# A graph attention kernel: the GAT node stage as one block in groups of four row blocks

**Profiler page.** One profiled execution on the slowest core, in us unless ns is written; L12 is line 12 of the kernel. 1 busy time (PEld: TensorE's weight loads), 2 busy tenths in 40 slices (PEclk: granted clock), 3 DMA queues, 4 the chain that ended last, 5 costly groups with the idle time before them and its releaser, 6 DMA issues. The chain is left out here.

```text
span 3494.0 us, 61295 instructions
## 1 busy us (share of the span) xinstructions
PE 2215.2 (63%) x18013; PEld 1959.9 (56%) x18014; DVE 2100.4 (60%) x5067; ACT 359.1 (10%) x901; POOL 1662.1 (48%) x1676
## 2 busy tenths in 40 slices
PE   4399999985999844183686432615554833665664
PEld 2299999974999733173575322514542423554542
DVE  4588888887333373074587740624568824677876
ACT  0111111111000011000000010000002711111101
POOL 0177777730000003777775027777750067777710
PEclk9699999985555565555555555757667955777887
DMA  1266666641222304264563023625542654665640
GB/s 32 84 189 187 184 185 186 186 119 47 76 78 75 92 1 131 58 188 115 163 178 112 33 66 88 167 71 151 153 108 78 261 160 140 191 181 175 181 139 19
DMA packets 268485, 439.16 MB, mean 126 GB/s; under 512 B 50324, under 2 KB 156546, under 8 KB 264610
## 3 DMA queue, kind: packets, MB, share of 16 engines
q1 hardware_dynamic: 201762, 271.75, 24.7%
q0 software_dynamic: 66560, 165.39, 18.6%
HBM read 329.19 MB, written 107.76 MB: 125 GB/s over the span
## 5 line engine op out<-in xcount | busy, mean ns | idle before, releaser
L985 POOL DMA_INDIRECT rows<-gat_table,idx_src x832 | 815.3, 980 | 514.1 <-POOLq L1677 261.1
L695 POOL DMA_INDIRECT rows<-rel_src_table,idx x416 | 435.4, 1047 | 299.3 <-DVE idx L1314 153.9
L935 DVE TENSOR_TENSOR acc<-acc,psum 128x136 f32 (+1 forms) x1248 | 369.9, 296 | 171.7 <-DVE acc L935 43.3
L913 PE MATMUL psum<-rows,wide_a 128*128 128x136 f32 x1664 | 367.0, 388 | 50.6 <-issue 26.2
L913 PEld LDWEIGHTS psum<-rows,wide_a 128*128 128x128 f32 x1664 | 318.5, 277 | 62.3 <-issue 35.7
L671 PE MATMUL psum<-weighted,onehot 128*128 128x128 f32 x832 | 322.1, 491 | 0.2 <-DVE weighted L633 0.2
L1137 POOL DMA_INDIRECT x_nodes<-typed_table,idx_typed x212 | 203.8, 961 | 214.9 <-DMA h_t_spill<-h_t 150.6
L1092 PE MATMUL psum<-dst_parts,onehot_t 128*128 x2496 | 252.8, 178 | 38.2 <-DVE onehot_t L707 19.7
L808 PE MATMUL psum<-ident,h_nodes 128*104 128x128 f32 (+3 forms) x80 | 20.4, 424 | 404.2 <-DVE h_nodes L1066 387.7
L571 DVE TENSOR_TENSOR onehot<-iota,dst_local 128x512 bf16<-128x512 f32 (+1 forms) x209 | 143.8, 688 | 210.6 <-PE psum L673 210.2
L1092 PEld LDWEIGHTS psum<-dst_parts,onehot_t 128*128 128x128 bf16 x2496 | 212.8, 105 | 92.0 <-issue 45.0
(11 more groups left out here) (377 smaller groups left out, 4213.7 us busy)
## 6 DMA issues: line engine op xcount, KB each, us to landing
wide_a<-hot_rows SPq DMA_DIRECT2D x208, 256.0 KB
stash<-values SPq DMA_DIRECT2D x104, 256.0 KB
values<-stash SPq DMA_DIRECT2D x104, 256.0 KB, 2.7
hot_rows<-wide_a SPq DMA_DIRECT2D x104, 256.0 KB
onehot_t<-hot_t_rows SPq DMA_DIRECT2D x208, 128.0 KB
typed_table<-ring SPq DMA_DIRECT2D x25, 1024.0 KB, 3.9
edge_row<-dst_rows SPq DMA_DIRECT2D x106, 128.0 KB
edge_row<-relation_rows SPq DMA_DIRECT2D x106, 128.0 KB
```

The costliest lines, as they stand in the source:

```text
L695: nc.gpsimd.indirect_dma_start(out=rows[:, g, u, :], out_offset=None, in_=table[:, :], in_offset=bass.IndirectOffsetOnAxis(ap=idx[:, g * G ...
L913: last = nc.tensor.matmul(f.stages[n % len(f.stages)][:, (u % 2) * f.width:(u % 2 + 1) * f.width], f.onehot[:, q % HOT_RING, u, :], f.valu ...
L935: nc.vector.tensor_tensor(c.acc[:, windows[u], :], c.acc[:, windows[u], :], f.stages[n % len(f.stages)][:, (u % 2) * f.width:(u % 2 + 1) * ...
L985: nc.gpsimd.indirect_dma_start(out=rows[:, q % GAT_RING, u, 0:GAT_ROW], out_offset=None, in_=table[:, :], in_offset=bass.IndirectOffsetOnA ...
```

**Timings so far.**

- time, median of 3: 3498.59 us (3497.7 to 3500.18)
- the profiled execution: time, span: 3495.78 us, 3494.0 us
- mean granted TensorE clock: 0.692 of full speed
- PE, DVE, ACT, POOL busy: 2215.2 (63%), 2100.4 (60%), 359.1 (10%), 1662.1 us (48%)

**Reference program.**

```python
edge_index = jnp.stack([src, dst])
h = jnp.maximum(_layernorm(x, axis=-1), 0.0)
x = x + _L0_gnn_ref(h, L0_gnn_z, ..., edge_index, edge_type_200)
h = jnp.maximum(_layernorm(x, axis=-1), 0.0)
x = x + _L1_gnn_ref(h, edge_index, L1_gnn_W, L1_gnn_att_src, L1_gnn_att_dst, ...)
h = jnp.maximum(_layernorm(x, axis=-1), 0.0)
x = x + _L2_gnn_ref(h, edge_index, edge_weight, L2_gnn_W, L2_gnn_a_src, L2_gnn_a_dst)
h = jnp.maximum(_layernorm(x, axis=-1), 0.0)
x = x + _L3_gnn_ref(h, node_type_8, src, dst, edge_type_8, ...)
return x

# the node part of layer 1 (layer 2: the same with W transposed)
h = (x @ W).reshape(n, H, C)                    # H = 4 heads of C = 32
a_src = jnp.einsum('nhc,hc->nh', h, att_src)
a_dst = jnp.einsum('nhc,hc->nh', h, att_dst)
# the edge part: logits a_src[src] + a_dst[dst], softmax by dst, sum of alpha * h[src]
```

**Modification.**

`gat_node_phase` becomes one block without barriers inside. The layer norm's sums come from `bn_stats`, one instruction a row block, in two parts of 13 and 12 row blocks, and ScalarE applies the norm and the ReLU, one activation a row block. TensorE transposes and projects groups of four row blocks as they become ready, VectorE copies the transposes out of PSUM, ScalarE and VectorE take turns in copying the projections out, and SyncE stores `gat_table` group by group. `scale_heads` becomes one instruction over all row blocks. `norm_state`, cut below, allocates the two small tensors and four semaphores of the norm.

```diff
--- before.py
+++ after.py
@@ -384,6 +384,56 @@
     chain(nc.vector.reciprocal(c.rstd[:], c.rstd[:]))
     chain(nc.vector.tensor_tensor(c.h[:], c.h[:], c.rstd[:].unsqueeze(2).to_broadcast(wide), ALU.mult))
     chain(nc.vector.tensor_single_scalar(c.h[:], c.h[:], 0.0, ALU.max))
+
+
+NORM_PARTS = ((0, 13), (13, WINDOWS))
+
+
+def norm_stats(nc, c, n, dve, chain, part):
+
+    w0, w1 = NORM_PARTS[part]
+    for w in range(w0, w1):
+        last = nc.vector.bn_stats(n.stats[:, w, :], c.x[:, w, :])
+    chain(last)
+    st = n.stats[:, w0:w1, :]
+    mean, rstd, shift = c.mean[:, w0:w1], c.rstd[:, w0:w1], n.shift[:, w0:w1]
+    nc.vector.tensor_tensor(mean, st[:, :, 1], st[:, :, 4], ALU.add)
+    nc.vector.tensor_tensor(rstd, st[:, :, 2], st[:, :, 5], ALU.add)
+    chain(nc.vector.tensor_tensor(shift, st[:, :, 1], st[:, :, 4], ALU.subtract))
+    nc.vector.tensor_single_scalar(mean, mean, 0.5, ALU.mult)
+    nc.vector.tensor_scalar(rstd, rstd, 1.0 / D, 1e-5, ALU.mult, ALU.add)
+    chain(nc.vector.scalar_tensor_tensor(shift, shift, 0.25, shift, ALU.mult, ALU.mult))
+    nc.vector.tensor_tensor(rstd, rstd, shift, ALU.add).then_inc(n.stats_ready, 1)
+    dve.wait_ge(n.root_ready, part + 1)
+    chain(nc.vector.reciprocal(rstd, rstd))
+    nc.vector.scalar_tensor_tensor(shift, mean, -1.0, rstd, ALU.mult, ALU.mult).then_inc(n.shift_ready, 1)
+
+
+def norm_scale(nc, c, n, act, part):
+
+    w0, w1 = NORM_PARTS[part]
+    act.wait_ge(n.stats_ready, part + 1)
+    nc.scalar.activation(c.rstd[:, w0:w1], c.rstd[:, w0:w1], ACT.Sqrt).then_inc(n.root_ready, 1)
+    act.wait_ge(n.shift_ready, part + 1)
+    for w in range(w0, w1):
+        nc.scalar.activation(c.h[:, w, :], c.x[:, w, :], ACT.Relu, bias=n.shift[:, w:w + 1],
+                             scale=c.rstd[:, w:w + 1]).then_inc(n.h_ready, 1)
+
+
...
@@ -1643,56 +1693,112 @@
 
 def gat_node_phase(nc, c, weights, transpose_weights, att_src, att_dst, rows, a_dst, parts):
 
+    width = D + 2 * H4
+    groups = [(w, min(w + 4, WINDOWS)) for w in range(0, WINDOWS, 4)]
     with ExitStack() as st:
-        normalise(nc, c)
...
-        transpose_windows(nc, c, c.h, c.h_t)
-        project(nc, c, w_use[:], D + 2 * H4, rows)
-        with semaphore(nc, c, "vec_done") as vec_done, semaphore(nc, c, "table_out") as table_out, nc.Block() as block:
-            @block.vector
-            def _(dve):
-                split_three(nc, Chain(dve, vec_done), a_dst, [parts[:, :, k * H4:(k + 1) * H4] for k in range(3)],
-                            c.wide_a[:, :, 0:H4])
-
-            @block.sync
-            def _(sp):
-                sp.dma_start(c.gat_table.rearrange("(w n) d -> n w d", n=P), rows[:, :, 0:GAT_ROW]).then_inc(table_out, 16)
-                sp.wait_ge(table_out, 16)
+        def sb(name, shape, dt=F32):
+            return st.enter_context(nc.sbuf_tensor(unique(c, name), shape, dt))
+
+        def sem(name):
+            return st.enter_context(semaphore(nc, c, name))
+
+        w_in, w_use = sb("w_in", [D, D]), sb("w_use", [D, width])
+        product, att = sb("product", [D, 2, D]), sb("att", [P, 2, D])
+        h_t = sb("h_t", [D, N_PAD])
+        n = norm_state(nc, c, st)
+        weights_in, w_turned, w_ready, vec_done = sem("weights_in"), sem("w_turned"), sem("w_ready"), sem("vec_done")
+        turned, h_t_ready, projected = sem("h_turned"), sem("h_t_ready"), sem("projected")
+        taken_act, taken_dve, table_out = sem("rows_taken_act"), sem("rows_taken_dve"), sem("table_out")
+        block = st.enter_context(nc.Block())
+        turn_banks, proj_banks = c.banks[1:3], c.banks[4:8]
+
+        def by_act(w):
+
+            return (w + 1) // 2
+
+        @block.sync
+        def _(sp):
+            sp.dma_start(w_in[:], weights).then_inc(weights_in, 16)
+            sp.dma_start(att[:, 0, :], att_src.partition_broadcast(P)).then_inc(weights_in, 16)
+            sp.dma_start(att[:, 1, :], att_dst.partition_broadcast(P)).then_inc(weights_in, 16)
+            for w0, w1 in groups:
+                sp.wait_ge(taken_act, by_act(w1))
+                if w1 - by_act(w1):
+                    sp.wait_ge(taken_dve, w1 - by_act(w1))
+                sp.dma_start(c.gat_table[w0 * P:w1 * P, :].rearrange("(w n) d -> n w d", n=P),
+                             rows[:, w0:w1, 0:GAT_ROW]).then_inc(table_out, 16)
+            sp.wait_ge(weights_in, 48)
+            sp.wait_ge(table_out, 16 * len(groups))
+
+        @block.tensor
+        def _(pe):
+            pe.wait_ge(weights_in, 48)
+            nc.tensor.transpose(c.banks[0][:, 0:D], w_in[:], c.ident[:]).then_inc(w_turned, 1)
+
+            def turn(g):
+                w0, w1 = groups[g]
+                pe.wait_ge(n.h_ready, w1)
+                if g >= 2:
+                    pe.wait_ge(h_t_ready, g - 1)
+                for w in range(w0, w1):
+                    last = nc.tensor.transpose(in_bank(turn_banks[g % 2], w - w0, P), c.h[:, w, :], c.ident[:])
+                last.then_inc(turned, 1)
+
+            turn(0)
+            pe.wait_ge(w_ready, 1)
+            for g, (w0, w1) in enumerate(groups):
+                if g + 1 < len(groups):
+                    turn(g + 1)
+                pe.wait_ge(h_t_ready, g + 1)
+                for w in range(w0, w1):
+                    if w >= 4:
+                        if w % 2:
+                            pe.wait_ge(taken_dve, (w - 4) // 2 + 1)
+                        else:
+                            pe.wait_ge(taken_act, (w - 4) // 2 + 1)
+                    nc.tensor.matmul(proj_banks[w % 4][:, 0:width], h_t[:, w * P:(w + 1) * P], w_use[:],
+                                     start=True, stop=True).then_inc(projected, 1)
+
+        @block.scalar
+        def _(act):
+            for part in range(len(NORM_PARTS)):
+                norm_scale(nc, c, n, act, part)
+            for w in range(0, WINDOWS, 2):
+                act.wait_ge(projected, w + 1)
+                nc.scalar.copy(rows[:, w, :], proj_banks[w % 4][:, 0:width]).then_inc(taken_act, 1)
+
+        @block.vector
+        def _(dve):
+            chain = Chain(dve, vec_done)
+            norm_stats(nc, c, n, dve, chain, 0)
+            dve.wait_ge(w_turned, 1)
+            chain(nc.vector.tensor_copy(w_use[:, 0:D], c.banks[0][:, 0:D] if transpose_weights else w_in[:]))
+            chain(nc.vector.tensor_tensor(product[:], w_use[:, 0:D].unsqueeze(1).to_broadcast([D, 2, D]), att[:], ALU.mult))
+            nc.vector.tensor_reduce(w_use[:, D:width], product[:].rearrange("p a (h k) -> p (a h) k", h=H4), AX.X,
+                                    ALU.add).then_inc(w_ready, 1)
+            norm_stats(nc, c, n, dve, chain, 1)
+
+            def turn(g):
+                w0, w1 = groups[g]
+                dve.wait_ge(turned, g + 1)
+                nc.vector.tensor_copy(h_t[:, w0 * P:w1 * P], turn_banks[g % 2][:, 0:(w1 - w0) * P]).then_inc(h_t_ready, 1)
+
+            turn(0)
+            for g, (w0, w1) in enumerate(groups):
+                if g + 1 < len(groups):
+                    turn(g + 1)
+                for w in range(w0 + 1, w1, 2):
+                    dve.wait_ge(projected, w + 1)
+                    nc.vector.tensor_copy(rows[:, w, :], proj_banks[w % 4][:, 0:width]).then_inc(taken_dve, 1)
+            dve.wait_ge(taken_act, by_act(WINDOWS))
+            dve.wait_ge(taken_dve, WINDOWS - by_act(WINDOWS))
+            split_three(nc, chain, a_dst, [parts[:, :, k * H4:(k + 1) * H4] for k in range(3)], c.wide_a[:, :, 0:H4])
 
 
 def scale_heads(nc, chain, v, by, heads):
 
     v4 = v.rearrange("p w (h k) -> p w h k", h=heads)
-    for w in range(WINDOWS):
-        last = nc.vector.tensor_tensor(v4[:, w], v4[:, w],
-                                       by[:, w, :].unsqueeze(2).to_broadcast([P, heads, D // heads]), ALU.mult)
-    chain(last)
+    chain(nc.vector.tensor_tensor(v4, v4, by[:].unsqueeze(3).to_broadcast([P, WINDOWS, heads, D // heads]), ALU.mult))
 
 
 def layer1(nc, c, a):
```

More of the change, by code:

```diff
@@ L386, in layernorm, with norm_state @@
     chain(nc.vector.tensor_single_scalar(c.h[:], c.h[:], 0.0, ALU.max))
+NORM_PARTS = ((0, 13), (13, WINDOWS))
[24 more added lines that the diff above has]
+                             scale=c.rstd[:, w:w + 1]).then_inc(n.h_ready, 1)
+class Norm:
+    pass
+def norm_state(nc, c, st):
+    n = Norm()
+    n.stats = st.enter_context(nc.sbuf_tensor(unique(c, "norm_stats"), [P, WINDOWS, 6], F32))
+    n.shift = st.enter_context(nc.sbuf_tensor(unique(c, "norm_shift"), [P, WINDOWS], F32))
+    n.stats_ready = st.enter_context(semaphore(nc, c, "stats_ready"))
+    n.root_ready = st.enter_context(semaphore(nc, c, "root_ready"))
+    n.shift_ready = st.enter_context(semaphore(nc, c, "shift_ready"))
+    n.h_ready = st.enter_context(semaphore(nc, c, "h_ready"))
+    return n
 def normalise(nc, c):
@@ L1652, in gat_node_phase @@
-        c.h_t = st.enter_context(nc.sbuf_tensor(unique(c, "h_t"), [D, N_PAD], F32))
-        normalise(nc, c)
```

(6 more changed lines are left out.)

**Outcome.** The edit saved 1.4% of the run time.

The kernel after takes 3451.42 us (median of 4, 3447.23 to 3451.88) against 3499.0 for the kernel before; the ratio is 0.9861, 95% interval 0.9844 to 0.9879. The profiled execution, the fastest of the four, has a span of 3445.4 us and a mean granted clock of 0.695.

A forecast was written before the change was run, and what follows sets the result against it. The prediction took the kernel, where the change acts, to be bound by a serial row of small stages. With 40 us from the node stages and about 7 from `scale_heads`, it wrote 3498.6 - 48, about 3450 us, between 3435 and 3467.

The forecast's parts named there:

- Where the gain lies: Both GAT node stages: about 20 us saved in a layer, 40 in both, if layer 1's stage is as long.
- The statistics and the weights: New node stage: VectorE's 25 statistics at most 0.28 us each, 7 us; with small operations and weights about 12.
- ScalarE's last 12 row blocks: New node stage: ScalarE norms the last 12 row blocks at about its copies' 0.23 us each, 3 us.
- The rest after the norm: New node stage: 21 projections and about 13 transposes remain, at 0.24 and 0.22 us each, 8 us, with waits 10.
- The last store and the block's ends: New node stage: the last small store takes about 2.7 us, entry and exit of the block some 3.
- The addition: Whole kernel: 40 us from both node stages, about 7 from `scale_heads`; the sum written as 3498.6 - 48.
- `scale_heads`: Its four calls: one 3.49 us operation on all 3200 columns replaces 25 instructions over 5.2 us, saving about 7 us.
- That it all arrives at the end: Edge stages: the gathers that pace them simply start earlier, so all of the 48 us shows in the total time.
- The feared loss of TensorE's clock: Last 13 page slices: TensorE granted 5 tenths, 1136 us stretched by 6%, 68 us lost, about 3518 us; slower 0.02.

**Why the prediction was right, term by term.**

The prediction was 3450 us, 48 below before, and 3451.4 was measured, 47.6 below. The main cause of the gain is that the parts of the GAT node stage now run side by side instead of one after the other: a stage, from the moment `x` is complete to the first gather, takes 30 us where it took 50, with no less engine time (47.4 us of PE, DVE and ACT busy time in layer 1's stage, 44.9 before). A smaller part, 10 of the 40 us in both layers, is a shorter norm.

- **Where the gain lies.** The prediction took 20 us a layer from the node stages, 40 in both, and assumed that layer 1's stage is as long as layer 2's. The traces show 49.8 to 30.4 and 50.4 to 29.7 us: 40.1.
- **What makes it.** Exchanging only the norm saved 13.7 us, 10.1 of them in the two stages. All but the norm, with the new `scale_heads`, saved 22.6, 15.1 of them in the stages. Together they save 47.6 and 40.1: 11 us more than the sum by the times, 15 by the stages. With the weights' load held back until the norm was done, 11.4 us were lost, 12.9 in the stages, so nearly all of this surplus is work that the norm hides: mainly the load of the weights, which TensorE had 3.8 us after the issue when it lay in the open, and the first transposes. Storing the table in groups is worth 7.7 us, 9.2 in the stages: with one store at the end the kernel took 3459.1. If these add, 22 of the 40 us (12.9 and 9.2) are shown by runs to be overlap, 10 are the norm's own, and about 8 were not divided by a run. The barriers belong to these 8: in layer 2 before, the four pauses between the blocks are 0.5, 0.3, 0.3 and 0.3 us, too little to be the gain.
- **The statistics and the weights** were put at about 12 us by VectorE's 0.28 us an instruction; they took 10.0. A `bn_stats` on a row block took 0.20 us (2.61 / 13).
- **ScalarE's last 12 row blocks** were put at 3 us by the 0.23 us of its copies; they took 4.7, 0.39 each. This is the term that was too small. The size was taken from a copy without operands of its own for scale and bias, and its 0.23 us were TensorE's pace (25 projections in 6.03 us): a copy by itself takes 0.27, and two that stood ready in the kernel after took 0.41 together. The Trainium skill, page "ScalarE: Activation LUTs", section "What ACT_TABLE_LOAD costs", gives 186 ns + 0.833 ns a column for an activation, 93 ns more for each per-partition operand, and an overlap of 93 ns for activations back to back. That makes an estimate of 386 ns for 128 columns and two operands, and the trace agrees with 393 (4.72 us for 12).
- **The rest after the norm**, 21 projections and about 13 transposes at 0.24 and 0.22 us each, was put at 8 us and with waits at 10; from the last activation to the last copy passed 8.9 in layer 2. The assumption behind it held: ScalarE's first copy of a projection starts only as its last activation ends, and only four projections are done by then. That TensorE's 8 us in it came out at 8.3 busy is in part luck. The prices were those of the kernel before, where the projections ran at a granted clock of 1.00 and layer 2's transposes at 0.52; after, the same stretch mixes both levels (0.78 in layer 2, 0.72 in layer 1, where it lasts 9.6 us).
- **The last store and the block's ends** were put at 2.7 and 3 us, 5.7 together. Entry took 1.7, and from the last copy to the first gather passed 4.3: 6.0. The last store, of 66 KB, landed 2.9 us after its issue.
- The errors have both signs (2 too much, 1.7 too little, 1.1 too much, 0.3 too little), so the sum of 30 to 31 us came out 1 above the measured 29.7. That it lies so close is luck; that the stage would fall by about 20 us is not.
- **The addition** of the prediction, 40 from the stages and 7 from `scale_heads`, gives 47 and not the 48 that it took off; this changes nothing in the outcome.
- **`scale_heads`** was put at 7 us; the traces show 6.6. Alone in the kernel before it saved 7.8, where the runs of one kernel lie up to 5 us apart. The Trainium skill, page "VectorE: DVE Perf Modes", section "The TRN2 errata — SBUF-src ops pay a fixed extra latency per instruction", has (N + 151) / 0.96 ns for an fp32 `tensor_tensor` add of N columns. For the 3200 columns of this multiplication that makes an estimate of 3491 ns, and the trace agrees with 3491.
- **That it all arrives at the end**, since the edge stages simply start earlier, held to about 2 us: layer 1's edge stage and output went from 658.5 to 657.4 us, with 3.3 us of `scale_heads` saved inside, and layer 2's edge stage from 575.7 to 576.2. The feared loss of TensorE's clock did not come: layer 3 was granted 0.74 in both traces.

One belief of the experiments was wrong. That transposing the first row blocks during the norm buys 4 us a layer was not so: with all transposes held back until the norm was done, the stages grew by 1.5 and 3.3 us, and the kernel's median by 2.0. Why the loss is no larger was not divided by a run. In layer 1 of that run TensorE's clock rose 2 us earlier than in the kernel after, although the work began 9 us later; in layer 2, the layer with the larger loss, it rose 2 us later. And the fifth projection waits in both kernels for ScalarE's first copy, which comes only after the last activation.

**What to carry to other kernels.**

A chain of small blocks that end in barriers can be sized from its rows: add up what must still follow the last producer, engine by engine, and compare that with the wall time from the first input to the first consumer. Look for gains that two parts have only together, here a load of 4 us that hides behind a norm once both lie in one block. When a term is sized by a similar instruction, see that it has the same operands: the activation with per-partition scale and bias took 0.39 us where plain copies followed each other at 0.23. See also that its pace is its own: the 0.23 was that of the projections which the copies followed.

**What the runs showed of the hardware that was not expected.**

Starting TensorE 9 us earlier, but in bursts, did not bring its clock up earlier on the whole. In the kernel after it worked in bursts with gaps from 7.9 and 7.8 us after `x` on in layers 1 and 2, and the granted clock rose from 1.2 to 2.4 GHz at 22.0 and 20.4 us after `x`. With the transposes held back until the norm was done it began 16.7 and 16.6 us after `x`, worked without gaps, and the clock rose at 20.1 and 22.2 us. The same four projections took 2.15 us at the one level and 1.09 at the other.
